# A two-layer graph attention kernel with a residual norm: second-layer affine one unit later, residual and last norm two units later, projections over three PSUM banks

## The chip, the cores and the metric

The kernel runs on one core of a Trainium2 chip. The metric is the device time of one execution in microseconds (us), the median of three runs. Engines: PE is TensorE's matmul side, PEld its weight load, DVE is VectorE, ACT is ScalarE, POOL is GpSimd, and SP (SyncE) issues every DMA.

## What is computed

64 graphs of 128 nodes with 384 features pass through two attention layers; then the input is added and each node's row is normalised. For each layer, cut to what matters:

```python
for l in range(2):
    m_left, m_right, h_lin = h @ W_left[l].T, h @ W_right[l].T, h @ W_lin[l].T + b_lin[l]
    u_left, u_right = (h @ m.swapaxes(1, 2) / sqrt(384) for m in (m_left, m_right))
    u = u_left * triu(adj, k=0) + u_right * swapaxes(triu(adj, k=1), 1, 2)
    e = exp(u) * adj
    ctx = (e / (e.sum(2) + 1e-10)) @ h_lin
    h = relu((ctx - mean) / (std + 1e-3) * ln_a[l] + ln_b[l])
out = layernorm(x + h)      # eps 1e-5
```

## The kernel before

**Tiling.** Four graphs make a group; there are 16 groups (`NG`), and a group in one layer is a unit, 32 in all (`NU`). `layer_of(k)` and `group_of(k)` say what unit k is: apart from the ends, an odd unit works on layer 0 of a group and an even one on layer 1 of the group before it. `step(k)` is written out once for each engine, and the order of the calls in it is the order of that engine's queue; nothing reorders it. Engines meet through counting semaphores: `need(engine, semaphore, count)`.

**One unit on PE.** All products are made in three passes, high by high, high by low and low by high parts, by `product3`. Unit k runs `values(0..2)` (h @ W_lin into the two banks `ps_v`), `projection(0..5)` (h @ W_left and W_right, 9 matmuls of 512 columns each, into the two banks `ps_n`), with `context(0..3)` of the unit before between the first four (e times the values, into the single bank `ps_c`), then `values(3)` and `scores` (into `ps_u`). `projection(o)` writes bank o % 2, so it waits until `n_low(o - 2)` has been read out of it: `need(pe, dve_nlo, 6 * k + o - 1)`. The last scores need all six `n_low`.

**ACT and DVE beside it.** For each projection ACT makes `n_hi` (`n_high`), and DVE subtracts it from the same bank for `n_lo` (`n_low`). For each context ACT copies `ps_c` to `c_sb` (`c_copy`) and DVE takes `stats`. After the fourth come `aggregate` and `layernorm_scalars` (gain, shift). DVE also makes `v_bias`, the masked scores (`masked`, which gives `um` and `ex`), and the next unit's inputs: in an even unit `x_turn` and `h_split` of the x of a later group, in an odd unit `h_turn` and `h_split` of the layer 0 result, which SP has shuffled by 16 DMAs (`shuffle_h`).

**Layer 1's end, before the change.** Layer 1 of a group is unit n (even). In unit n + 1 (odd) its context is normalised: at the end of that unit `centre` and `affine` of graphs 0 and 1 on DVE, `normalize` of 2 and 3 on ACT and their `affine` (two multiplies and adds by a1_bc, b1_bc) on POOL. In unit n + 2 (even) DVE adds x and takes statistics (`residual`, in place in `c_sb`, then `bn_stats` into fbn), `final_scalars` and `final_shift`, and ACT writes `y_out` (`final_apply`). `final_of(k)` gives the group for which unit k does this.

**Buffers.** `c_sb[0]` holds the contexts of layer 1, `c_sb[1]` those of layer 0. `t_bank`, `x_bank` and `c_bank` are banks of PSUM that transposes and the last contexts borrow; `ps_t` serves only them. Units 1 and 30 (`late`) turn h by transposes on PE instead of the shuffle.

Of the kernel before, what the change touches and what calls it, by code (L numbers as in the profile page):

```python
# [14 lines left out]
def gnn_resnorm_kernel(nc, x, adj, w_left, w_right, w_lin, b_lin, ln_a, ln_b, out):  # L15
# [15 lines left out]
    G = 4  # L31
# [18 lines left out]
    with ExitStack() as ctx:  # L50
# [58 lines left out]
        ps_n = [bank(f"ps_n{i}") for i in range(2)]  # L109
        ps_u = [bank(f"ps_u{i}") for i in range(2)]  # L110
        ps_c = bank("ps_c")
        ps_t = bank("ps_t")

        t_bank = [ps_t, ps_c, ps_v[1]]
        x_bank = [ps_t, ps_c, ps_n[1]]
        wlin_bank = [ps_u + [ps_n[0]], [ps_c] + ps_v]

        def c_bank(q, k):

            return ps_c if k < NU or q % 2 == 0 else ps_t  # L120
# [142 lines left out]
        def _(sp):  # L263
# [32 lines left out]
            def shuffle_h(k):  # L296

                g = group_of(k + 1)
                first = unit_of(g, 0)
                sp.wait_ge(dve_norm, 2 * g + 2)  # L300
                sp.wait_ge(act_norm, 2 * (first + 1))
# [43 lines left out]
            for k in range(2, NU + 1):  # L345
                if k % 2:
# [4 lines left out]
                    continue  # L351
                g = final_of(k)
                if g is not None and g + 1 < NG - 2:
                    load_xres(g + 1)
                if (k + 2) // 2 + 2 < NG + 2:
                    load_x((k + 2) // 2 + 2)
                if this_shuffles(k + 1):
                    shuffle_h(k + 1)
# [13 lines left out]
        def _(pe):  # L372
# [16 lines left out]
            def step(k):  # L389
# [70 lines left out]
                def transposes(c):  # L460
# [3 lines left out]
                    dst = t_bank[c]  # L464
                    if c == 1:
                        need(pe, act_c, 4 * k)
                    if c == 2:
                        need(pe, dve_vb, 4 * (k + 1))
                    for q in range(G):
                        if c == 0:  # L470
                            if q < 2:
                                need(pe, dve_norm, 2 * g + q + 1)
                            else:
                                need(pe, act_norm, 2 * first + q - 1)
                        last = nc.tensor.transpose(dst[:, q * P:(q + 1) * P],
                                                   columns(c_sb[first % 2][:, q, 0:H], c), ident[:, :])
# [71 lines left out]
        def _(act):  # L548
# [13 lines left out]
            def step(k):  # L562
# [22 lines left out]
                def c_copy(q):  # L585
                    need(act, pe_c, 4 * (k - 1) + q + 1)
                    nc.scalar.activation(c_sb[pb][:, q, :], c_bank(q, k)[:, 0:HV], ACT.Copy)\
                        .then_inc(act_c, 1)

                def n_high(o):  # L590
# [4 lines left out]
                                         ps_n[o % 2][:, :].rearrange("p (q i) -> p q i", q=G),  # L595
# [9 lines left out]
                def final_apply(q, g):  # L605
                    need(act, dve_fshift, g + 1)
                    if g < NG - 1 and q == 0:
                        need(act, d_out, 16 * (g + 1))
                    nc.scalar.activation(out_buf(g)[:, q, :], c_sb[unit_of(g, 1) % 2][:, q, 0:H], ACT.Identity,
# [84 lines left out]
                v_high(2)  # L694
                n_high(0)
                if before:
                    c_copy(0)
                if late(k):
                    v_high(3)
# [3 lines left out]
                from_x = not late(k) and layer_of(k + 1) == 0  # L703
                if from_x:
                    h_next(0)
# [3 lines left out]
                if from_x:  # L709
                    h_next(1)  # L710
                if this_shuffles(k):
                    h_next(0)
                    h_high(0)
# [3 lines left out]
                if from_x:  # L717
                    h_next(2)
                if this_shuffles(k):
                    h_next(1)  # L720
                    h_high(1)
                if before and late(k):
                    normalize(2)
                n_high(4)
                if before and late(k):
                    normalize(3)
                if this_shuffles(k):
                    h_next(2)
                    h_high(2)
# [5 lines left out]
                if late(k):  # L735
                    for c in range(KC):
                        h_next(c)
                    h_high(2)
                else:
                    if before:  # L740
                        normalize(2)
                        normalize(3)
                    v_high(3)
                if final is not None:
                    for q in range(G):
                        final_apply(q, final)
# [7 lines left out]
        def _(dve):  # L754
# [12 lines left out]
            def step(k):  # L767
# [4 lines left out]
                final = final_of(k)  # L772

# [21 lines left out]
                def n_low(o):  # L795
# [3 lines left out]
                                            ps_n[o % 2][:, :].rearrange("p (q i) -> p q i", q=G),  # L799
# [32 lines left out]
                def centre(q):  # L832
                    if q == 0:
                        need(dve, dve_mv, 4 * k)
                        if normed == 0:
                            dve.wait_ge(d_small, 16 * 4)
                    c = c_sb[pb][:, q, 0:H]
# [9 lines left out]
                def residual(q, g):  # L847
# [11 lines left out]
                    nc.vector.scalar_tensor_tensor(z, z, 0.0, x_of[:, q, :], ALU.max, ALU.add)\  # L859
                        .then_inc(dve_y, 1)  # L860
                    need(dve, dve_y, 4 * g + q + 1)
                    nc.vector.bn_stats(fbn[:, q, :], z).then_inc(dve_fbn, 1)
# [9 lines left out]
                def final_apply(q, g):  # L872
                    nc.vector.tensor_scalar(out_buf(g)[:, q, :], c_sb[unit_of(g, 1) % 2][:, q, 0:H],
# [53 lines left out]
                if k == NU - 1:  # L927
# [10 lines left out]
                    for q in range(KC):  # L938
                        centre(q)
# [6 lines left out]
                if k == NU:  # L946
# [12 lines left out]
                    centre(0)  # L959
                    centre(1)  # L960
# [11 lines left out]
                if before:  # L972
                    masked(0)
                v_bias(0)
                if before:
                    masked(1)
                v_bias(1)
                if k == 0:
                    w_lo_part(0, 0, c_sb[1][:, 0:KC, 0:H])
                    w_lo_part(0, 1, y_out[:, 0:KC, :])  # L980
                if final is not None:
                    residual(0, final)
                v_bias(2)
                if final is not None:
                    residual(1, final)
                if late(k):
                    n_low(0)
# [26 lines left out]
                if this_shuffles(k):  # L1014
                    n_low(0)
                    stats(0)
                    n_low(1)
                    stats(1)
                    h_turn(0)
# [4 lines left out]
                    h_split(0)  # L1024
# [4 lines left out]
                    h_split(1)  # L1029
                    n_low(4)  # L1030
                    layernorm_scalars()
                    h_split(2)
                    n_low(5)
                    v_bias(3)
                    for q in range(2):
                        centre(q)
                    for q in range(2):
                        affine(q, normed)
                    return
                g = group_of(k + 1)  # L1040
                x_turn(g, 0)
                n_low(0)
                if before:
                    stats(0)
                if final is not None:
                    residual(2, final)
                x_turn(g, 1)
# [3 lines left out]
                if final is not None:  # L1051
                    residual(3, final)
                    final_scalars(final)
                h_split(0)
# [4 lines left out]
                h_split(1)  # L1059
# [4 lines left out]
                h_split(2)  # L1064
                if final is not None:
                    final_shift(final)
# [7 lines left out]
                n_low(5)  # L1074
                v_bias(3)
# [16 lines left out]
        def _(pool):  # L1092
            def step(k):
# [4 lines left out]
                final = final_of(k)  # L1098

# [83 lines left out]
                v_low(2)  # L1183
                if late(k):
# [9 lines left out]
                if last_layer:  # L1194
                    affine(2, normed)
                    affine(3, normed)
# [42 lines left out]
```

## Time and profile before

| | |
|---|---|
| median of 3 runs | 875.44 us (874.93 to 875.53) |
| the profiled execution | 875.09 us |
| its span, first to last instruction | 873.4 us |
| PE busy | 827.8 us, 95% |
| DVE, ACT, POOL busy | 677.3 us (78%), 486.3 us (56%), 404.8 us (46%) |
| mean granted TensorE clock | 0.991 of full |

The profiled execution is within 0.35 us of the median and can stand for it; 1.7 us lie outside its span. A busy PE is one with a matmul in flight. Its matmuls overlap, so where rows of PE are read, the distance from one start to the next tells more than a duration.

### The profile page before, as it was taken

What the parts mean: (1) busy time and instruction counts of PE and PEld (TensorE: products, weight loads), DVE (VectorE), ACT (ScalarE), POOL (GpSimd) and SP (SyncE); (2) the same over time, 40 slices, a digit from 0 to 9 for tenths busy, and PEclk for the clock granted to TensorE, in tenths of its full rate; (3) what the DMA queues carried; (4) which work ended last, traced back from release to release, by engine and by line L of the source; (5) the groups of instructions that cost most, each with busy time, mean ns of one, the idle gap of its engine ahead of it and who ended that gap; (6) DMA issues with size and microseconds to landing.
All of it is one profiled execution on the core that took longest, in us unless ns stands there. A gap on an engine that the chain in (4) does not pass through costs nothing.

```text
span 873.4 us, 13335 instructions
## 1 busy us (share of the span) xinstructions
PE 827.8 (95%) x4492; PEld 739.1 (85%) x4492; DVE 677.3 (78%) x1375; ACT 486.3 (56%) x853; POOL 404.8 (46%) x407
## 2 busy tenths in 40 slices
PE   8999999999999999999999999999999999999990
PEld 7888889888898887888888898888988988899880
DVE  5666695977959688695977959789596987958777
ACT  5545654566465565655556455565655656455633
POOL 2323463634637344364534637345364534636234
PEclk9999999999999999999999999999999999999996
DMA  8701215033150422305033150422405123140001
GB/s 239 191 23 41 44 40 131 13 92 78 37 121 13 103 68 72 86 22 142 19 89 81 38 121 14 102 68 62 97 13 129 41 84 73 38 121 1 26 12 72
DMA packets 126434, 62.34 MB, mean 71 GB/s; under 512 B 98976, under 2 KB 126112, under 8 KB 126368
## 3 DMA queue, kind: packets, MB, share of 16 engines
q1 hardware_dynamic: 126368, 61.50, 28.1%
q8 instruction: 36, 0.59, 0.3%
q14 instruction: 30, 0.25, 0.1%
HBM read 37.88 MB, written 12.58 MB: 58 GB/s over the span
## 4 chain that ended last, share of the span: by engine, by line
PE 46%; DVE 24%; POOL 15%; issue 7%; ACT 7%; DMA 1%; SPq 0%; POOLq 0%; ACTq 0%; DVEq 0%
PE ps_n L375 8%; PE ps_n L377 7%; PE ps_n L376 7%; DVE n_lo L798 5%; POOL v_lo L1115 4%; DVE hT_lo L898 4%; PE ps_v L375 4%; PE ps_v L377 4%; PE ps_v L376 4%; POOL c_sb L1137 4%; PE ps_u L375 3%; POOL ex L1102 3%; PE ps_u L377 3%; PE ps_u L376 3%; DVE bn L805 3%
## 5 line engine op out<-in xcount | busy, mean ns | idle before, releaser
L1115 POOL TENSOR_TENSOR v_lo<-vb,v_hi 128x384 fp32r<-128x384 f32 x128 | 137.9, 1078 | 122.8 <-ACT v_hi L582 122.8
L594 ACT ACTIVATE n_hi<-ps_n 128x512 fp32r<-128x512 f32 x192 | 114.1, 594 | 143.4 <-PE ps_n L377 143.4
L798 DVE TENSOR_TENSOR n_lo<-ps_n,n_hi 128x512 fp32r<-128x512 f32 x192 | 130.6, 680 | 79.4 <-ACT n_hi L594 79.2
L1127 POOL TENSOR_TENSOR std<-mv,half 128x4 f32<-128x4 f32 x32 | 39.1, 1223 | 204.8 <-DVE mv L813 204.8
L375 PE MATMUL ps_n<-hT_hi,wL_hi 128*128 128x512 f32 x288 | 114.2, 397 | 17.9 <-DVE n_lo L798 17.7
L375 PE MATMUL ps_v<-wlinT_hi,hT_hi 128*128 128x384 f32 x384 | 129.4, 337 | 1.7 <-DVE vb L792 1.5
L377 PE MATMUL ps_v<-wlinT_hi,hT_lo 128*128 128x384 f32 x384 | 128.8, 335 | 0.0
L376 PE MATMUL ps_v<-wlinT_lo,hT_hi 128*128 128x384 f32 x384 | 128.6, 335 | 0.0
L375 PE MATMUL ps_u<-n_hi,hT_hi 128*128 128x256 f32 x384 | 110.2, 287 | 4.6 <-DVE n_lo L798 4.6
L377 PE MATMUL ps_n<-hT_hi,wL_lo 128*128 128x512 f32 x288 | 113.2, 393 | 0.0
L376 PE MATMUL ps_n<-hT_lo,wL_hi 128*128 128x512 f32 x288 | 113.2, 393 | 0.0
L375 PE MATMUL ps_n<-hT_hi,wR_hi 128*128 128x512 f32 x288 | 113.0, 392 | 0.1
L377 PE MATMUL ps_n<-hT_hi,wR_lo 128*128 128x512 f32 x288 | 112.6, 391 | 0.0
L376 PE MATMUL ps_n<-hT_lo,wR_hi 128*128 128x512 f32 x288 | 112.3, 390 | 0.0
L376 PE MATMUL ps_u<-n_lo,hT_hi 128*128 128x256 f32 x384 | 108.4, 282 | 0.0
L377 PE MATMUL ps_u<-n_hi,hT_lo 128*128 128x256 f32 x384 | 108.4, 282 | 0.0
L792 DVE TENSOR_TENSOR vb<-ps_v,b_bc 128x384 f32<-128x384 f32 x128 | 70.5, 551 | 44.7 <-PE ps_v L377 38.9
L582 ACT ACTIVATE v_hi<-vb 128x384 fp32r<-128x384 f32 x128 | 66.5, 520 | 46.9 <-DVE vb L792 44.9
L375 PEld LDWEIGHTS ps_n<-hT_hi,wL_hi 128*128 128x128 f32 x288 | 54.1, 188 | 31.2 <-DVE n_lo L798 22.2
L375 PEld LDWEIGHTS ps_u<-n_hi,hT_hi 128*128 128x128 f32 x384 | 73.1, 190 | 7.8 <-DVE n_lo L798 7.7
L1102 POOL TENSOR_TENSOR ex<-ex,adjT 128x256 f32<-128x256 f32 x64 | 54.3, 849 | 53.2 <-ACT ex L570 53.2
L375 PEld LDWEIGHTS ps_v<-wlinT_hi,hT_hi 128*128 128x128 f32 x384 | 72.2, 188 | 4.4 <-DVE vb L792 2.2
(121 smaller groups left out, 1852.3 us busy)
## 6 DMA issues: line engine op xcount, KB each, us to landing
x_in<-in_x_dram SPq DMA_DIRECT2D x60, 192.0 KB, 3.8
out_dram<-y_out SPq DMA_DIRECT2D x15, 768.0 KB, 4.1
x_res<-in_x_dram SPq DMA_DIRECT2D x14, 768.0 KB, 4.5
h_full<-c_sb SPq DMA_DIRECT2D x224, 48.0 KB, 2.0
adjT<-in_adj_dram SPq DMA_DIRECT2D x64, 64.0 KB, 3.2
adj_in<-in_adj_dram SPq DMA_DIRECT2D x16, 256.0 KB, 2.7
x_in<-in_x_dram SPq DMA_DIRECT2D x3, 768.0 KB, 4.3
c_sb<-in_L_gnn_W_left_dram SPq DMA_DIRECT2D x2, 576.0 KB, 6.9
```

The costliest lines, as they stand in the source:

```text
L375: nc.tensor.matmul(dst, s_hi, m_hi, start=first, stop=False)
L376: nc.tensor.matmul(dst, s_hi, m_lo, start=False, stop=False)
L377: return nc.tensor.matmul(dst, s_lo, m_hi, start=False, stop=last)
L582: nc.scalar.activation(v_hi[n % 2][:, q, 0:H], vb[:, q % 2, :], ACT.Copy)\
L594: nc.scalar.activation(n_hi[:, ch, :, side, :], ps_n[o % 2][:, :].rearrange("p (q i) -> p q i", q=G), ACT.Copy).then_inc(act_nhi, 1)
L792: nc.vector.tensor_tensor(vb[:, q % 2, :], ps_v[q % 2][:, 0:H], b_bc[:, layer_of(n), :], ALU.add).then_inc(dve_vb, 1)
L798: nc.vector.tensor_tensor(n_lo[:, ch, :, side, :], ps_n[o % 2][:, :].rearrange("p (q i) -> p q i", q=G), n_hi[:, ch, :, side, :].bitcast(F32),
L898: nc.vector.tensor_tensor(lo, src, hi.bitcast(F32), ALU.subtract).then_inc(dve_tlo, 1)
L1102: nc.gpsimd.tensor_tensor(ex[:, p], ex[:, p], adjT[normed % 2][:, 2 * p:2 * p + 2, :], ALU.mult).then_inc(pool_e, 1)
L1115: nc.gpsimd.tensor_tensor(v_lo[n % 2][:, q, 0:H], vb[:, q % 2, :], v_hi[n % 2][:, q, 0:H].bitcast(F32), ALU.subtract)\
L1127: nc.gpsimd.tensor_tensor(std[:, :], mv[:, :, 1], half[:, :], ALU.pow)\
L1137: nc.gpsimd.tensor_tensor(z, z, a1_bc[:, :], ALU.mult).then_inc(pool_za, 1)
```

## The change

Four things change together.

1. `ps_t` is dropped and `ps_n` gets a third bank. `projection(o)` writes bank o % 3 and waits for `n_low(o - 3)`. Transposes and the last contexts borrow `ps_n[0]` and `ps_n[2]`.
2. `affine_of(k)`: graphs 0 and 1 are centred and scaled on DVE in the even unit n + 2, between its first three `v_bias`; POOL's `affine` of 2 and 3 comes there behind `v_low(2)`, ahead of `power_std` and `v_low(3)`.
3. `final_of(k)`: `residual`, `final_scalars`, `final_shift` and `final_apply` come in the odd unit n + 3. `residual` writes `y_out` instead of `c_sb`; `final_apply` works in place there. Each `c_copy(q)` of that unit waits for the same unit's `residual(q)`.
4. In DVE's queue both `masked` come ahead of `v_bias(0)`, and the `h_split`s and `x_turn`s take other places; SP issues the shuffle ahead of the x loads, and `load_xres` and the output in odd units.

Units 31 and 32 and their order of work on DVE, ACT and POOL stay as they were.

```diff
-        ps_n = [bank(f"ps_n{i}") for i in range(2)]
+        ps_n = [bank(f"ps_n{i}") for i in range(3)]
...
-        ps_t = bank("ps_t")
-
-        t_bank = [ps_t, ps_c, ps_v[1]]
-        x_bank = [ps_t, ps_c, ps_n[1]]
+        t_bank = [ps_n[0], ps_c, ps_v[1]]
+        x_bank = [ps_n[2], ps_c, ps_n[1]]
...
         def final_of(k):
 
-            return group_of(k - 2) if k >= 2 and layer_of(k - 2) == 1 else None
+
+            if k == NU - 2 or k == NU:
+                return group_of(k - 2)
+            return group_of(k - 3) if k % 2 and 5 <= k < NU - 1 else None
+
+        def affine_of(k):
+
+            return group_of(k - 2) if k % 2 == 0 and 4 <= k < NU else None
...
+        def summed(g):
+
+            return y_out if g < NG - 2 else c_sb[unit_of(g, 1) % 2]
...
-                    need(pe, dve_nlo, 6 * k + o - 1)
+                    need(pe, dve_nlo, 6 * k + o - 2)
                     for c in range(KC):
-                        last = product3(ps_n[o % 2][:, :],
+                        last = product3(ps_n[o % 3][:, :],
...
                 def c_copy(q):
                     need(act, pe_c, 4 * (k - 1) + q + 1)
+                    if final is not None and k % 2:
+                        need(act, dve_y, 4 * final + q + 1)
...
+                if scaled is not None:
+                    affine(2, scaled)
+                    affine(3, scaled)
                 if late(k):
                     v_low(3)
...
-                if last_layer:
-                    affine(2, normed)
-                    affine(3, normed)
```

The rest of the diff is order. First DVE in an even unit (4 to 28), from the second `v_bias` to the third `n_low`; before:

```order
L792 TENSOR_TENSOR vb<-ps_v1,b_bc 128x384
L859 SCALAR_TENSOR_TENSOR c_sb0<-c_sb0,x_res 128x384
L862 BN_STATS fbn<-c_sb0 128x6
...
L798 TENSOR_TENSOR n_lo<-ps_n1,n_hi 128x4x128
L805 BN_STATS bn<-c_sb1 128x6
L859 SCALAR_TENSOR_TENSOR c_sb0<-c_sb0,x_res 128x384
L862 BN_STATS fbn<-c_sb0 128x6
L867 BN_AGGR fmv<-fbn 128x2 x4
L869 TENSOR_SCALAR fvar<-fmv 128x4
L898 TENSOR_TENSOR hT_lo1<-x_in1,hT_hi1 128x512
L910 STREAM_TRANSPOSE x_in1<-x_in1 128x512
L798 TENSOR_TENSOR n_lo<-ps_n0,n_hi 128x4x128
```

and now, the same stretch:

```order
L828 TENSOR_TENSOR vb<-ps_v1,b_bc 128x384
L875 SCALAR_TENSOR_TENSOR c_sb0<-c_sb0,mv,a1_bc 128x384
L881 SCALAR_TENSOR_TENSOR c_sb0<-c_sb0,gain,b1_bc 128x384
...
L834 TENSOR_TENSOR n_lo<-ps_n1,n_hi 128x4x128
L841 BN_STATS bn<-c_sb1 128x6
L950 STREAM_TRANSPOSE x_in1<-x_in1 128x512
L834 TENSOR_TENSOR n_lo<-ps_n2,n_hi 128x4x128
```

Between the second and the third `n_low` stood the residual of graph 3, its scalars, a split and a turn; now a turn alone is left, and the third `n_low` reads a third bank.

ACT in an odd unit (5 to 29), from the third `n_high` to the sixth; before:

```order
L594 ACTIVATE n_hi<-ps_n 128x4x128
L587 ACTIVATE c_sb<-ps_c 128x386
L635 ACTIVATE h_full<-h_full,b_col,a_col 128x512
L643 ACTIVATE hT_hi<-h_full 128x512
L594 ACTIVATE n_hi<-ps_n 128x4x128
L587 ACTIVATE c_sb<-ps_c 128x386
L635 ACTIVATE h_full<-h_full,b_col,a_col 128x512
L643 ACTIVATE hT_hi<-h_full 128x512
L594 ACTIVATE n_hi<-ps_n 128x4x128
L635 ACTIVATE h_full<-h_full,b_col,a_col 128x512
L643 ACTIVATE hT_hi<-h_full 128x512
L594 ACTIVATE n_hi<-ps_n 128x4x128
```

and now:

```order
L608 ACTIVATE n_hi<-ps_n 128x4x128
L601 ACTIVATE c_sb<-ps_c 128x386
L623 ACTIVATE y_out<-y_out,fshift,rstd 128x384 x2
L649 ACTIVATE h_full<-h_full,b_col,a_col 128x512
L608 ACTIVATE n_hi<-ps_n 128x4x128
L601 ACTIVATE c_sb<-ps_c 128x386
L657 ACTIVATE hT_hi<-h_full 128x512
L649 ACTIVATE h_full<-h_full,b_col,a_col 128x512
L608 ACTIVATE n_hi<-ps_n 128x4x128
L657 ACTIVATE hT_hi<-h_full 128x512
L649 ACTIVATE h_full<-h_full,b_col,a_col 128x512
L608 ACTIVATE n_hi<-ps_n 128x4x128
```

Two of the four `final_apply` stand ahead of the fourth `n_high`, and each of the three copies to hT_hi now stands one projection later.

## Rows read from the trace of the kernel before

**Rows 1.** The page, busy time, its share of the span, and instructions.
```profile
PE 827.8 (95%) x4492; PEld 739.1 (85%) x4492; DVE 677.3 (78%) x1375; ACT 486.3 (56%) x853; POOL 404.8 (46%) x407
```
**Rows 2.** Windows, odd and even unit: us, PE, PEld, DVE, ACT, POOL busy; clock, DMA.
```profile
298.92:324.55 25.63, 25.34 (x140) 22.88 (x139) 19.01 (x36) 15.45 (x26) 11.51 (x12) 1.00 0.31 75
324.55:351.60 27.05, 25.68 (x141) 22.60 (x140) 22.93 (x51) 14.70 (x27) 13.88 (x14) 1.00 0.28 66
```
**Rows 3.** Waits of PE: us in total, times, longest us.
```profile
PE ps_n L375 <- DVE n_lo L798: 17.7, 13, 1.4
PE ps_u L375 <- DVE n_lo L798: 4.6, 15, 0.5
```
**Rows 4.** Timeline of PE, even unit: start us, us, ... [idle before <-releaser].
```profile
333.69 0.39 PE L377 MATMUL ps_n<-hT_hi,wR_lo 128*128 128x512 f32 x1
334.08 0.41 PE L375 MATMUL ps_c<-v_hi,e_hi 128*128 128x386 f32 x1
...
339.70 0.34 PE L377 MATMUL ps_c<-v_hi,e_lo 128*128 128x386 f32 x1
341.41 0.53 PE L375 MATMUL ps_n<-hT_hi,wL_hi 128*128 128x512 f32 x1 [1.36 <-DVE n_lo L798]
```
**Rows 5.** Timeline of PE, end of the odd unit.
```profile
321.01 0.28 PE L377 MATMUL ps_u<-n_hi,hT_lo 128*128 128x256 f32 x1
321.58 0.38 PE L375 MATMUL ps_u<-n_hi,hT_hi 128*128 128x256 f32 x1 [0.29 <-DVE n_lo L798]
```
**Rows 6.** Timeline of DVE, even unit.
```profile
336.48 0.64 DVE L798 TENSOR_TENSOR n_lo<-ps_n,n_hi 128x512 fp32r<-128x512 f32 x1
...
337.52 0.54 DVE L859 SCALAR_TENSOR_TENSOR c_sb<-c_sb,x_res 128x384 f32<-128x384 f32 x1
...
338.68 0.38 DVE L867 BATCH_NORM_AGGREGATE fmv<-fbn 128x2 f32<-128x6 f32 x4
...
339.93 0.86 DVE L910 STREAM_TRANSPOSE x_in<-x_in 128x512 f32<-128x512 f32 x1
340.70 0.66 DVE L798 TENSOR_TENSOR n_lo<-ps_n,n_hi 128x512 fp32r<-128x512 f32 x1
```
**Rows 7.** Timeline of DVE, odd unit.
```profile
306.49 0.69 DVE L798 TENSOR_TENSOR n_lo<-ps_n,n_hi 128x512 fp32r<-128x512 f32 x1 [2.16 <-ACT n_hi L594]
...
318.26 0.65 DVE L818 SCALAR_TENSOR_TENSOR den<-std,den 128x4 f32<-128x4 f32 x1
...
319.15 1.00 DVE L824 SCALAR_TENSOR_TENSOR shift<-mv,gain 128x4 f32<-128x4 f32 x1
...
320.84 0.68 DVE L798 TENSOR_TENSOR n_lo<-ps_n,n_hi 128x512 fp32r<-128x512 f32 x1
...
322.96 2.51 DVE L844 SCALAR_TENSOR_TENSOR c_sb<-c_sb,gain,b_bc 128x384 f32<-128x384 f32 x2
```
**Rows 8.** Timeline of POOL, odd unit.
```profile
318.85 1.29 POOL L1148 TENSOR_TENSOR mask<-adj_in,side_of 128x512 f32<-128x512 f32 x1
```
**Rows 9.** Timeline of ACT, odd unit and end of the even one.
```profile
318.24 0.91 ACT L643 ACTIVATE hT_hi<-h_full 128x512 fp32r<-128x512 f32 x1
319.06 0.58 ACT L594 ACTIVATE n_hi<-ps_n 128x512 fp32r<-128x512 f32 x1
...
348.61 2.49 ACT L609 ACTIVATE y_out<-c_sb,fshift,rstd 128x384 f32<-128x384 f32 x4
```
**Rows 10.** Timeline of DVE and of PE, start of unit 1.
```profile
39.44 0.68 DVE L779 TENSOR_TENSOR um<-ps_u,mask 128x512 f32<-128x512 f32 x1
...
40.53 0.55 DVE L792 TENSOR_TENSOR vb<-ps_v,b_bc 128x384 f32<-128x384 f32 x1
...
39.58 0.45 PE L375 MATMUL ps_v<-wlinT_hi,hT_hi 128*128 128x384 f32 x1 [1.32 <-DVE vb L792]
```
**Rows 11.** Timelines of SP and DVE: a shuffle issued, and its first reader.
```profile
347.74 10.27 SPq L306 DMA_DIRECT2D h_full<-c_sb  x16
...
362.86 1.60 DVE L904 STREAM_TRANSPOSE h_full<-h_full 128x512 f32<-128x512 f32 x2
```

More of the change, by code:

```diff
@@ L350, in _ @@
                         load_adj((k + 1) // 2 + 2)
[L351 to L358, printed above, removed]
+                    if g is not None:
+                        load_xres(g + 1)
+                else:
+                    if this_shuffles(k + 1):
+                        shuffle_h(k + 1)
+                    if (k + 2) // 2 + 2 < NG + 2:
+                        load_x((k + 2) // 2 + 2)
                 if g is not None:
@@ L694, in step @@
                 v_high(2)
+                if late(k):
+                    n_high(0)
+                    c_copy(0)
+                    v_high(3)
+                    n_high(1)
+                    c_copy(1)
+                    n_high(2)
+                    c_copy(2)
+                    n_high(3)
+                    c_copy(3)
+                    normalize(2)
+                    n_high(4)
+                    normalize(3)
+                    n_high(5)
+                    for c in range(KC):
+                        h_next(c)
+                    h_high(2)
+                    if final is not None:
+                        for q in range(G):
+                            final_apply(q, final)
+                    return
+                if this_shuffles(k):
+                    n_high(0)
+                    c_copy(0)
+                    n_high(1)
+                    c_copy(1)
+                    n_high(2)
+                    c_copy(2)
+                    if final is not None:
+                        final_apply(0, final)
+                        final_apply(1, final)
+                    h_next(0)
+                    n_high(3)
+                    c_copy(3)
+                    h_high(0)
+                    h_next(1)
+                    n_high(4)
+                    h_high(1)
+                    h_next(2)
+                    n_high(5)
+                    h_high(2)
+                    if final is not None:
+                        final_apply(2, final)
+                        final_apply(3, final)
+                    v_high(3)
+                    normalize(2)
+                    normalize(3)
+                    return
                 n_high(0)
@@ L697, in step @@
                     c_copy(0)
-                if late(k):
-                    v_high(3)
+                h_next(0)
                 n_high(1)
@@ L702, in step @@
                     c_copy(1)
-                from_x = not late(k) and layer_of(k + 1) == 0
-                if from_x:
-                    h_next(0)
+                h_next(1)
                 n_high(2)
@@ L716, in step @@
                     c_copy(3)
[L717 to L723, printed above, removed]
-                n_high(4)
[L725 to L729, printed above, removed]
+                h_next(2)
+                n_high(4)
                 n_high(5)
@@ L734, in step @@
                     w_hi_parts(1, [c_sb[1][:, 0:KC, 0:H], y_out[:, 0:KC, :]])
[L735 to L746, printed above, removed]
+                if before:
+                    normalize(2)
+                    normalize(3)
+                v_high(3)
             act.wait_ge(dve_const, 1)
@@ L938, in step @@
                     for q in range(KC):
[L939 removed]
+                        centre(q, normed)
                     n_low(5)
@@ L973, in step @@
                     masked(0)
+                    masked(1)
                 v_bias(0)
[L975 to L985, printed above, removed]
-                if late(k):
+                if late(k):
+                    if scaled is not None:
+                        for q in range(2):
+                            centre(q, scaled)
+                        for q in range(2):
+                            affine(q, scaled)
+                    v_bias(1)
+                    if final is not None:
+                        residual(0, final)
+                    v_bias(2)
+                    if final is not None:
+                        residual(1, final)
                     n_low(0)
@@ L1014, in step @@
                 if this_shuffles(k):
+                    if final is not None:
+                        residual(0, final)
+                    v_bias(1)
+                    if final is not None:
+                        residual(1, final)
+                    v_bias(2)
+                    if final is not None:
+                        residual(2, final)
+                        residual(3, final)
+                        final_scalars(final)
                     n_low(0)
@@ L1018, in step @@
                     stats(1)
+                    if final is not None:
+                        final_shift(final)
                     h_turn(0)
@@ L1028, in step @@
                     adj_turn()
-                    h_split(1)
+                    h_split(0)
                     n_low(4)
                     layernorm_scalars()
-                    h_split(2)
+                    h_split(1)
                     n_low(5)
                     v_bias(3)
[L1035 to L1038, printed above, removed]
+                    h_split(2)
                     return
+                if scaled is not None:
+                    centre(0, scaled)
+                    affine(0, scaled)
+                v_bias(1)
+                if k == 0:
+                    w_lo_part(0, 0, c_sb[1][:, 0:KC, 0:H])
+                    w_lo_part(0, 1, y_out[:, 0:KC, :])
+                if scaled is not None:
+                    centre(1, scaled)
+                    affine(1, scaled)
+                v_bias(2)
                 g = group_of(k + 1)
                 x_turn(g, 0)
+                x_turn(g, 1)
                 n_low(0)
@@ L1058, in step @@
                     stats(2)
-                h_split(1)
+                h_split(0)
                 n_low(3)
@@ L1063, in step @@
                     aggregate()
-                h_split(2)
-                if final is not None:
-                    final_shift(final)
+                h_split(1)
                 if k == 0:
@@ L1074, in step @@
                 n_low(5)
+                h_split(2)
                 v_bias(3)
```

55 lines of the change are left out of this document (26 added, 29 removed).

## The prediction

> **What bounds the kernel now.** I read the page's busy times first: PE is busy for 95% of the span, DVE for 78%, ACT and POOL for about half [rows 1]. So PE sets the pace, and the change adds and takes no matmul. Whatever it gives must come out of the stretches in which PE waits for somebody. The two windows, each from the first values matmul of a unit to that of the next, say where these are: the odd unit takes 25.63 us and PE is busy for 25.34 of them, the even one takes 27.05 us with 25.68 busy [rows 2]. Two units cost 52.68 us, and the even one is the longer by 1.42 although it has the same matmuls.
>
> The list of waits names the cause [rows 3]: 13 times in the run a projection waited for an `n_low`, 17.7 us in all, and 15 times a score did, 4.6 us in all. Thirteen is the number of even units 4, 6, ... 28, those that have a `residual` in them. The timeline of PE shows one of them [rows 4]: the last matmul of `context(3)` starts at 339.70 and the first of `projection(4)` at 341.41. Two context matmuls start 0.18 apart when nothing holds them, so 341.41 - 339.70 - 0.18 = 1.53 us are lost, a little more than the 1.36 of idle time that the row shows, because the matmuls overlap. The first matmul behind the stall also takes 0.53 us instead of 0.39, which adds about 0.13. In the same unit `context(1)` starts 0.38 behind the projection matmul in front of it instead of 0.23: 0.15 lost [rows 4]. The third loss lies in the odd unit: two score matmuls 0.57 apart instead of 0.12, where the last `n_low` is late [rows 5]; with its slow first matmul that is 0.55.
>
> Everything else in a pair of units is matmuls at their own pace: 52.68 - 1.81 - 0.55 = 50.3 us. A kernel with no wait left would gain 2.36 us a pair.
>
> **The stall of 1.53 us.** With two banks `projection(4)` needs `n_low(2)`, which starts at 340.70 and takes 0.66: it ends at 341.36, and PE goes on 0.05 later [rows 4, 6]. The edit takes this away twice over.
>
> With a third bank `projection(4)` needs `n_low(1)`, done at 336.48 + 0.64 = 337.12 [rows 6], against the 339.88 at which PE wants to start. `projection(5)` then needs `n_low(2)`; it starts nine matmuls of some 0.23 later, at 341.9, after the 341.36 of the old order. The bank alone removes the stall.
>
> The new order alone would too. From the start of `n_low(1)` to that of `n_low(2)` DVE now spends 340.70 - 336.48 = 4.22 us. A turn, which has 0.77 from its start to the next [rows 6], the `n_low` and one stats remain between them, under 2 us. `n_low(2)` then waits only for ACT.
>
> **The 0.15 at `context(1)`.** It waits for `c_copy(0)`, as all contexts share one bank, and ACT was late since the unit began late on DVE and POOL: the affines of the unit before ran on into it, DVE's until 325.47, almost 1 us past the unit's start at 324.55 [rows 2, 7]. These are gone from that place. I take the 0.15 as gained.
>
> **The odd unit's 0.55.** `n_low(5)` starts at 320.84 [rows 7]. It is not late for want of a bank, and its data were there: `n_hi` started at 319.06 and took 0.58 [rows 9]. DVE was late. In the new order there stand before it, behind the adjacency's turn, one `h_split`, `n_low(4)`, the scalars and one more `h_split`: the same number of the same kinds as before. (The split that stood earlier, in DVE's slack, now comes after `n_low(5)`.) Two of the three scalars take 0.65 and 1.00 us there for 128x4 numbers, and the second ends at 320.15, just where POOL's mask ends, 318.85 + 1.29 = 320.14 [rows 7, 8]. Both masks keep their place. So I keep this stall at 0.55. Bounds: it goes altogether if DVE comes 0.5 us earlier (0), and it grows by what ACT or DVE comes later.
>
> ACT is the one to fear there. Ahead of `n_high(5)` it now has two `final_apply` more, at 2.49 / 4 = 0.62 each, and one `h_high` less, at 319.06 - 318.24 = 0.82 [rows 9]. The balance is +0.42 us: `n_high(5)` ends at 320.06 instead of 319.64, still 0.8 before DVE comes to it at 320.84 [rows 7].
>
> **The eight operations that move within DVE.** The four affine operations of DVE leave the end of the odd unit and go between the first three `v_bias` of the even one; the four residuals, each with its statistics, go to the front of the odd unit. In the odd unit DVE was idle for 2.16 us before the first `n_low` and this is one of several such pauses [rows 7]; the window counts 25.63 - 19.01 = 6.6 us of idle time in it against 4.1 in the even unit [rows 2]. A residual and its statistics take 338.68 - 337.52 = 1.16 us, so four cost 4.6 and with the aggregates 5.0 [rows 6]; the affines that leave are 2.51 and two `centre` of about the 0.54 of a residual, 3.6 [rows 6, 7]. The odd unit gets 1.4 us more to do and the even one as much less. Both fit. I price the moves at nothing; the cover is this idle time. If it were gone, each microsecond by which DVE then comes late to `n_low(5)` costs PE one.
>
> Here the trace shows a contention: two DVE affines took 2.51 us, 1.25 each, while POOL ran its own; a residual, which reads two tensors from SBUF as well, took 0.54 with POOL idle [rows 6, 7]. So a moved operation costs up to 0.7 more. Eight of them are at most 5.6 us a pair, spread over two stretches with 10.7 us of slack. The Trainium skill, "SBUF — State Buffer", section "SBUF: two separate sides", says that a DVE operation with two SBUF inputs and a GpSimd one exclude each other for the whole instruction. By that rule the lengthened scalars beside the mask are no accident, and the trace agrees to 0.01 us (320.15 against 320.14); it speaks against this change, which puts more such operations beside POOL's, and the second rival is its price.
>
> POOL's four affine operations now follow `v_low(2)`. POOL was busy for 13.88 us of the even unit's 27.05 [rows 2], and what follows them, the square root for the scalars, comes at the unit's end. No cost.
>
> **DMA.** A shuffle issues its 16 transfers from 347.74 for 10.27 us, until 358.0; its first reader starts at 362.86 and has no wait [rows 11]. Its release moves with the unit's end, and the x loads now come behind it. `load_xres` and the output in odd units have a whole pair of units of time. No cost.
>
> **The start.** In unit 1 DVE is still splitting weights, and PE waits there for the first `v_bias` [rows 10]. The second `masked` now comes ahead of it: 40.53 - 39.44 = 1.09 us, once. The last units keep their order: nothing.
>
> **The sum.** 13 x (1.53 + 0.13 + 0.15) = 23.5 us gained, 1.1 lost, 22.4 net. The profiled execution took 875.09, so 852.7; the median of the runs is 0.35 higher: **853.0 us**, 2.6% less. A difference of under 0.2%, 1.8 us, could not be told from none.
>
> **Rivals.**
> - *The odd stall goes too* (DVE's 0.5 us come back, as the unit before ends earlier): another 14 x 0.55 = 7.7 us (units 3 to 29; the fifteenth such wait is unit 31's), so 845.3. Against it: DVE is held beside the masks, whose place does not change. 8%.
> - *The port takes part of it back.* DVE and POOL hold each other up in the odd unit's front, where residuals meet `v_low`, `e_low` and `times_adj`. Four residuals at 0.7 more are 2.8 us; of them about 2.1 are covered by the pause of 2.16 [rows 7], and 0.7 reach `n_low(5)`: 14 x 0.7 = 10 us, so 863. For it: POOL's queue there is dense. Against it: after the third `n_low` DVE waits for ACT again. 16%.
> - *ACT's queue turns it over.* The first `final_apply` waits for fshift, that for POOL's power, that for the last residual; behind it wait `h_next(0)`, `n_high(3)` and `c_copy(3)`, and DVE's turn stands behind fshift too. If this chain comes more than 1.8 us (the gain of a pair) late at the fourth `n_low`, the kernel is slower: at 2.4 us it loses 0.6 a pair, 13 x 0.6 + 1 = 9 us, 884. For it: four engines in a row. Against it: the last residual has to be done before the first `n_low` in DVE's queue, and the first `final_apply` is wanted by ACT only after the third `n_high`, two projections later. 5%.
> - *Nothing comes of it*: the projection waits on as before, for a hidden reason such as a count that is one off. The count fell by one with the bank, so 875 to 876. 3%.
>
> **Numbers.** The forecast has 68%, by itself 850 to 857. With the odd stall gone below and the port above, 846 to 863 should hold the time 8 times in 10. Faster by over 0.2%: 0.92; within: 0.03; slower: 0.05.
>
> **What would show it.** Right: no wait of `ps_n` for `n_low` in even units, which last 25.3 us; odd ones 25.6 with the score's wait still at 0.29; PE about 97% busy; in unit 1 the wait for vb 2.4 us instead of 1.32. Wrong: odd units above 26 us, a wait of ps_c for ACT, `residual` rows at 1.2 us, or h_full turned late.

## The result, and the profile after

The changed kernel takes 853.21 us (median of 4, 850.95 to 853.71) against 875.18 before: the ratio of the means is 0.9744, 95% interval 0.9726 to 0.9763. The forecast was 853.0. The profiled execution took 852.78 with a span of 851.1.

The waits of PE, in total, times and longest, answer to [rows 3]:

```profile
PE ps_u L385 <- DVE n_lo L834: 4.3, 14, 0.5
PE ps_v L385 <- DVE vb L828: 3.8, 3, 2.9
```

The wait of the projections for `n_low`, 17.7 us in 13 times, is gone. That of the scores is nearly what it was: 4.3 us in place of 4.6, as unit 3 no longer has it. The wait for a `v_bias`, 1.3 us at its longest in the kernel before, is now 2.9. The windows, again from unit to unit (odd, even, odd, even), answer to [rows 2]:

```profile
243.23:268.90 25.67, 25.38 (x140) 22.93 (x139) 23.00 (x48) 17.25 (x30) 12.13 (x12) 1.00 0.43 96
268.90:293.94 25.04, 25.04 (x140) 22.83 (x139) 19.77 (x39) 12.15 (x23) 12.74 (x13) 1.00 0.15 50
293.94:319.61 25.67, 25.38 (x141) 22.92 (x140) 23.00 (x48) 17.25 (x30) 12.12 (x12) 1.00 0.45 98
319.61:344.66 25.05, 25.05 (x141) 22.85 (x140) 19.77 (x39) 12.15 (x23) 12.76 (x13) 1.00 0.15 48
```

The even unit fell from 27.05 to 25.05 us, and PE is busy in all of it; the odd one stayed, 25.63 and 25.67. DVE's load has changed sides: 23.00 us in the odd unit (19.01 before), 19.77 in the even one (22.93 before). A pair costs 50.71 us in the windows. Over the whole run, from the wait in unit 5 (164.51 us) to that in unit 29 (772.94), twelve pairs took 608.43 us, 50.70 each.

The odd unit's stall is where it was. PE first, then DVE, in the timelines:

```profile
316.06 0.28 PE L387 MATMUL ps_u<-n_hi,hT_lo 128*128 128x256 f32 x1
316.63 0.39 PE L385 MATMUL ps_u<-n_hi,hT_hi 128*128 128x256 f32 x1 [0.29 <-DVE n_lo L834]
```

```profile
309.82 0.69 DVE L834 TENSOR_TENSOR n_lo<-ps_n,n_hi 128x512 fp32r<-128x512 f32 x1 [1.08 <-ACT n_hi L608]
...
313.31 0.64 DVE L854 SCALAR_TENSOR_TENSOR den<-std,den 128x4 f32<-128x4 f32 x1
...
314.20 1.01 DVE L860 SCALAR_TENSOR_TENSOR shift<-mv,gain 128x4 f32<-128x4 f32 x1
...
315.90 0.68 DVE L834 TENSOR_TENSOR n_lo<-ps_n,n_hi 128x512 fp32r<-128x512 f32 x1
```

The idle time and the two long scalars are those of [rows 5, 7] to 0.01 us. Note the first row, the fourth `n_low`: DVE stood still for 1.08 us, waiting for ACT's fourth `n_hi`, and was late for the sixth `n_low` all the same.

The start of unit 1 is the place that went otherwise than forecast. PE, then DVE:

```profile
36.88 0.34 PE L387 MATMUL ps_v<-wlinT_hi,hT_lo 128*128 128x384 f32 x1
40.08 0.67 PE L385 MATMUL ps_v<-wlinT_hi,hT_hi 128*128 128x384 f32 x1 [2.86 <-DVE vb L828]
40.55 0.53 PE L386 MATMUL ps_v<-wlinT_lo,hT_hi 128*128 128x384 f32 x1
40.87 0.53 PE L387 MATMUL ps_v<-wlinT_hi,hT_lo 128*128 128x384 f32 x1
```

```profile
37.94 0.68 DVE L815 TENSOR_TENSOR um<-ps_u,mask 128x512 f32<-128x512 f32 x1
38.66 0.90 DVE L820 TENSOR_TENSOR ex<-um 128x256 f32<-128x256 f32 x1
39.48 1.01 DVE L828 TENSOR_TENSOR vb<-ps_v,b_bc 128x384 f32<-128x384 f32 x2
```

The second masked sum took 0.90 us beside POOL's product with adj, where it had 0.45, so the `v_bias` came later than the 1.09 of the `um` and `ex` rows alone. And after the pause the matmuls start 0.32 us apart, eight times, where they had been 0.175 apart. In windows of 4 us around it (sixth column from the left of the engines' times: granted clock):

```profile
34.00:38.00 4.00, 3.22 (x19) 2.90 (x18) 3.96 (x5) 1.63 (x2) 1.96 (x1) 1.00 0.37 83
38.00:42.00 4.00, 1.92 (x6) 1.92 (x7) 2.46 (x5) 1.97 (x5) 2.06 (x3) 0.77 1.21 287
42.00:46.00 4.00, 4.00 (x18) 3.54 (x17) 0.56 (x1) 1.32 (x3) 3.57 (x5) 0.81 0.49 93
```

The granted clock is the 0.77 and the 0.81: part of each of the last two windows ran at the lower of its two levels, 1.2 GHz instead of 2.4, after PE had stood for about 3 us.

### The profile page after: what moved, and what is told of

It is laid out like the page before. It is cut to its first block, busy times and chain, and to the rows that moved or that the text cites. A ratio compares the mean times of both kernels' runs of the same rounds, so it can differ in the third digit from the quotient of the medians.

```text
span 851.1 us, 13375 instructions
## 1 busy us (share of the span) xinstructions
PE 821.1 (96%) x4492; PEld 743.7 (87%) x4492; DVE 689.4 (81%) x1375; ACT 476.1 (56%) x853; POOL 396.4 (47%) x407
## 4 chain that ended last, share of the span: by engine, by line
PE 79%; DVE 11%; issue 4%; ACT 4%; POOL 0%; POOLq 0%; ACTq 0%; DVEq 0%
PE ps_n L387 12%; PE ps_n L385 12%; PE ps_n L386 12%; PE ps_v L385 7%; PE ps_v L387 7%; PE ps_v L386 7%; PE ps_u L385 5%; PE ps_u L387 4%; PE ps_u L386 4%; DVE n_lo L834 3%; PE ps_c L387 2%; PE ps_c L386 2%; PE ps_c L385 2%; ACT y_out L623 2%; DVE hT_lo L938 2%
## 5 line engine op out<-in xcount | busy, mean ns | idle before, releaser
L1169 POOL TENSOR_TENSOR v_lo<-vb,v_hi 128x384 fp32r<-128x384 f32 x128 | 133.6, 1044 | 159.8 <-ACT v_hi L594 159.8
L1156 POOL TENSOR_TENSOR ex<-ex,adjT 128x256 f32<-128x256 f32 x64 | 51.9, 810 | 75.4 <-ACT ex L582 75.4
L815 DVE TENSOR_TENSOR um<-ps_u,mask 128x512 f32<-128x512 f32 x64 | 44.2, 691 | 44.8 <-PE ps_u L387 44.8
```

The lines of the kernel that those rows point to most:

```text
L815: nc.vector.tensor_tensor(um[:, p].rearrange("p q s i -> p (q s i)"), ps_u[p][:, :], mask[g % 2][:, 2 * p:2 * p + 2].rearrange("p q s i -> ...
L1156: nc.gpsimd.tensor_tensor(ex[:, p], ex[:, p], adjT[normed % 2][:, 2 * p:2 * p + 2, :], ALU.mult).then_inc(pool_e, 1)
L1169: nc.gpsimd.tensor_tensor(v_lo[n % 2][:, q, 0:H], vb[:, q % 2, :], v_hi[n % 2][:, q, 0:H].bitcast(F32), ALU.subtract)\
```

## The experiments

Times are medians. Ratios are of means and stand against the kernel before on the same chip, which took 874.86 to 875.22 us there. Where a run is set against the changed kernel, that kernel's median of 853.21 is meant; its four runs spread over 2.8 us, so a difference of under 1 us says nothing without the traces.

**bank_only.** The kernel before, with the bank alone:

```diff
-        ps_n = [bank(f"ps_n{i}") for i in range(2)]
+        ps_n = [bank(f"ps_n{i}") for i in range(3)]
...
-                    need(pe, dve_nlo, 6 * k + o - 1)
+                    need(pe, dve_nlo, 6 * k + o - 2)
```

> The kernel before, with the third projection bank and nothing else. The prediction's own reading (either edit alone removes the stall of 1.53 us): 13 x 1.66 = 21.6 us less, 853.6. A second reading: DVE is without a pause from 333.58 on in the even unit of the kernel before, and its sixth n_low ends at 347.68; a PE that was not held at the fifth projection would ask for it with its last scores at 324.55 + 22.16 = 346.71. Then the bank only moves the stall from the projection to the scores, where about 1.0 us stays: 13 x 0.65 = 8.5 us less, 866.7, with a wait of ps_u for n_lo of some 0.9 us in even units. Order alone decides everything (the bank hides nothing): 875.

863.9 us, ratio 0.9873 (0.9859 to 0.9888). No projection waits for an `n_low` any more, as the prediction said, but its conclusion that the bank alone is worth the whole stall falls. The stall has moved on to the scores of the same unit:

```profile
342.91 0.28 PE L376 MATMUL ps_u<-n_hi,hT_lo 128*128 128x256 f32 x1
343.83 0.39 PE L374 MATMUL ps_u<-n_hi,hT_hi 128*128 128x256 f32 x1 [0.64 <-DVE n_lo L799]
```

0.92 - 0.12 = 0.80 us lost there and 0.10 behind it, where 1.66 had gone at the projection: 0.76 gained a pair, 13 times that is 9.9 us, of the 11.0 measured against the same chip's 874.86. (Of the rest, 0.9 lies ahead of unit 1, where executions differ by as much without any change; see the balance below.) DVE's sixth `n_low` starts at 343.09 in this kernel, and DVE has no pause of over 0.21 us from 330.25 on. The bank let PE run ahead of the late engine; it made that engine no earlier.

**order_only.** The changed kernel, with two projection banks and `ps_t`:

```diff
-        ps_n = [bank(f"ps_n{i}") for i in range(3)]
+        ps_n = [bank(f"ps_n{i}") for i in range(2)]
...
-                    need(pe, dve_nlo, 6 * k + o - 2)
+                    need(pe, dve_nlo, 6 * k + o - 1)
```

> The changed kernel with two projection banks and ps_t as before. If the order is what counts, the third n_low comes 2 us or more before the fifth projection asks for it, and the time is that of the changed kernel within 1 us, 852.5 to 854.5. If the bank counts, a wait of ps_n for n_lo comes back: up to 13 x 1.5 = 20 us more, 873.

854.03 us, 0.9762 (0.9746 to 0.9778). The order, and with it all that moves between the units, gives all but about 1 us. The list of waits has one entry for that, once in the run and in unit 0, at 19.64 us:

```profile
PE ps_n L386 <- DVE n_lo L833: 0.9, 1, 0.9
```

**start_order and start_unit1.** In units 1 and 2, or in unit 1 only (`k > 1` and `k == 1` in place of `k > 2` and `k <= 2`), the second `masked` is behind the first `v_bias` again:

```diff
-                if before:
-                    masked(0)
-                    masked(1)
+                if before:
+                    masked(0)
+                if before and k > 2:
+                    masked(1)
                 v_bias(0)
+                if before and k <= 2:
+                    masked(1)
```

> The changed kernel, with the second masked behind the first v_bias again in units 1 and 2 only. The start theory: in unit 1 PE waited 2.86 us for vb instead of 1.32, then ran nine matmuls 0.32 apart instead of 0.175 at a granted clock of about half, and in unit 2 it waited 0.70 more; 1.5 + 1.7 + 1.0 = 4.2 us come back, 849.0, with no matmuls 0.32 apart. If only the masked itself counts (the prediction's 1.09): 852.1. If the slow matmuls belong to the stall of 1.3 us as well: 851.

> The changed kernel with the second masked behind the first v_bias in unit 1 only. If the loss at the start is the sum of unit 1's pause, the slow matmuls behind it and unit 2's wait, the first two come back (1.5 + 1.7 = 3.2) and unit 2's wait of 0.7 stays: 850.0. If unit 2's wait came only from unit 1's lateness: 849.0, as in start_order.

848.69 us, 0.9700 (0.9686 to 0.9715), and 850.09, 0.9715 (0.9702 to 0.9728). So the place of the second `masked` in these two units cost 4.5 us by the medians, and not 1.1. The traces, with the scatter ahead of unit 1 left out, say 4.1: unit 1 takes 31.20 us in the changed kernel and 28.10 in start_order, unit 2 26.40 and 25.39. In unit 2 DVE was late too, with the splits of the transposed h. In start_order PE waits 1.33 us in unit 1 and the clock stays whole:

```profile
38.00:42.00 4.00, 2.67 (x14) 2.45 (x14) 3.40 (x7) 2.20 (x5) 3.12 (x5) 1.00 1.11 301
```

**split_late.** The odd unit's second `h_split` behind the sixth `n_low`:

```diff
                     layernorm_scalars()
-                    h_split(1)
                     n_low(5)
+                    h_split(1)
                     v_bias(3)
```

> The changed kernel, with the second h_split of the odd unit behind the sixth n_low instead of ahead of it. If the odd unit's stall is DVE's queue, n_low(5) comes 0.76 us earlier, and 13 x 0.55 = 7.2 us go: 846.0, odd units 25.1 us. If the sixth n_low then waits for ACT (n_hi ends 0.46 us ahead of the next place in DVE's queue), still no stall. If the stall only moves to the next unit's values, which need that split: 853.

845.76 us, 0.9665 (0.9651 to 0.9679), 7.45 less than the changed kernel. The stall is gone from the list of waits but for the one of unit 31.

**mask_small.** From the third group on POOL's masks are cut down to two columns, so that most of the masking is left out:

```diff
-                        tri = side_of[:, side:side + 1, :].to_broadcast([P, G, P])
-                        nc.gpsimd.tensor_tensor(mask[g % 2][:, :, side, :], a[:, :, :], tri, ALU.mult)\
+                        w = P if g < 2 else 2
+                        tri = side_of[:, side:side + 1, 0:w].to_broadcast([P, G, w])
+                        nc.gpsimd.tensor_tensor(mask[g % 2][:, :, side, 0:w], a[:, :, 0:w], tri, ALU.mult)\
```

> The changed kernel, in which POOL's two mask operations write only the first two columns of each graph from the third group on (so most of the masks there are those of an earlier group: that part of the masking is left out). DVE's queue is as it was. If DVE is held by POOL's masks (port theory): the two long scalars of the odd unit fall from 0.64 and 1.01 us to about 0.16 each, n_low(5) starts 1.3 us earlier, as soon as its n_hi is there, and the odd unit's stall goes: 13 x 0.55 = 7.2 us less, 846.0. If these scalars are long for another reason (latency of the operation before): 853.2 and the same durations.

846.51 us, 0.9673 (0.9660 to 0.9687). DVE's timeline in an odd unit:

```profile
312.58 0.15 DVE L854 SCALAR_TENSOR_TENSOR den<-std,den 128x4 f32<-128x4 f32 x1
312.76 0.18 DVE L858 RECIPROCAL gain<-den 128x4 f32<-128x4 f32 x1
312.98 0.16 DVE L860 SCALAR_TENSOR_TENSOR shift<-mv,gain 128x4 f32<-128x4 f32 x1
```

The two scalars of 0.64 and 1.01 us need 0.15 and 0.16 when POOL's masks are short, so 1.34 us of DVE in each odd unit are waiting for POOL; the reciprocal between them, with one input, takes 0.18 in both kernels. The odd unit falls to 25.12 us. The Trainium skill, "SBUF — State Buffer", section "SBUF: two separate sides", states this exclusion for DVE operations with two SBUF inputs beside a GpSimd one that reads SBUF. These rows agree with it; others do not. In the changed kernel a split with two SBUF inputs takes 0.81 us, no more than the others (0.84 in the mean), although POOL's power, which also reads SBUF, had started before it:

```profile
311.55 1.01 POOL L1181 TENSOR_TENSOR std<-mv,half 128x4 f32<-128x4 f32 x1 [7.66 <-DVE mv L849]
311.99 0.81 DVE L938 TENSOR_TENSOR hT_lo<-h_full,hT_hi 128x512 fp32r<-128x512 f32 x1
```

Why this pair does not hold each other up, no run here shows.

**pool_end.** POOL's affines back at the end of the odd unit:

```diff
-                if scaled is not None:
-                    affine(2, scaled)
-                    affine(3, scaled)
...
                 if not late(k):
                     v_low(3)
+                if last_layer:
+                    affine(2, normed)
+                    affine(3, normed)
```

> The changed kernel with POOL's affine of graphs 2 and 3 back at the end of the odd unit; DVE's half stays in the even unit. If the place of POOL's half matters: POOL then runs until some 3 us into the even unit, its first product with adj starts late, c_copy(0) comes late, and the wait of the second context (0.15 us) comes back or grows: 13 x 0.15 to 13 x 0.5, 855 to 860. If it is hidden either way: 853.2 within 0.8.

853.38 us, 0.9750 (0.9736 to 0.9763): the same as the changed kernel. POOL does come later, as its timeline shows,

```profile
322.19 0.87 POOL L1193 TENSOR_TENSOR c_sb<-c_sb,b_bc 128x384 f32<-128x384 f32 x1
323.01 1.05 POOL L1156 TENSOR_TENSOR ex<-ex,adjT 128x256 f32<-128x256 f32 x1
```

where the product with adj starts at 323.01, 3.06 us behind the unit's start, against 0.80 in the changed kernel. `c_copy(0)` comes 1.04 us later by it (8.70 against 7.66 us behind the unit's start), and the second context, which waits for that copy, starts at 9.35 in both. So POOL's half of the move is worth nothing that could be measured, and the 0.15 at `context(1)` is gone without it (the even unit takes 25.08 us, against 25.05 in the changed kernel).

**final_later.** The first two `final_apply` behind the fourth `n_high`:

```diff
-                    if final is not None:
-                        final_apply(0, final)
-                        final_apply(1, final)
                     h_next(0)
                     n_high(3)
                     c_copy(3)
+                    if final is not None:
+                        final_apply(0, final)
+                        final_apply(1, final)
                     h_high(0)
```

> The changed kernel, with the first two final_apply of the odd unit behind n_high(3) and c_copy(3) instead of ahead of h_next(0). Unit 3 of the changed kernel has no final_apply, its fourth n_low comes 0.57 us earlier against PE than in units 5 to 29, and it has no stall, though DVE's queue from there on is the same. ACT theory: n_high(3) then waits only for PE, n_low(3) starts some 0.45 us earlier, the masks with it, and the stall of 0.55 shrinks to about 0.1: 13 x 0.45 = 5.9 us less, 847.3. DVE's queue alone (the prediction's reading): 853.2.

856.46 us, 0.9786 (0.9772 to 0.9799), 3.2 slower than the changed kernel: neither of the two expected. DVE's timeline shows why:

```profile
310.63 0.69 DVE L834 TENSOR_TENSOR n_lo<-ps_n,n_hi 128x512 fp32r<-128x512 f32 x1 [0.64 <-ACT n_hi L608]
...
314.50 0.69 DVE L834 TENSOR_TENSOR n_lo<-ps_n,n_hi 128x512 fp32r<-128x512 f32 x1 [0.61 <-ACT n_hi L608]
```

The fourth `n_low` comes 0.47 us earlier against the unit's start (15.41 us for 15.88), but the fifth now waits for ACT and comes 0.51 later. At their old place the two `final_apply`, 1.2 us, had delayed the fourth `n_high` by only 0.48 (15.26 against 14.78), since ACT would have waited for PE in the rest; at the new one they delay the fifth by 0.78 (18.66 against 17.88).

**final_end.** All four behind `h_high(2)`:

```diff
-                    if final is not None:
-                        final_apply(0, final)
-                        final_apply(1, final)
                     h_next(0)
...
                     if final is not None:
-                        final_apply(2, final)
-                        final_apply(3, final)
+                        for q in range(G):
+                            final_apply(q, final)
```

> The changed kernel, with all four final_apply of the odd unit behind h_high(2), where the last two stand. In final_later n_low(3) did start 0.47 us earlier against PE, but ACT had then 1.2 us more ahead of its fifth n_high and DVE waited there 0.61 for it. Here nothing is put ahead of a later n_high. If ACT's place is the cause: the odd unit's stall shrinks by 0.45 as in unit 3, 847.3. If the fourth n_high's place is not what holds DVE's queue, but the masks' place alone (they do not move): 853.2. If v_high(3), now as late as before but behind four, comes late for its context: more than 853.2.

847.44 us, 0.9685 (0.9671 to 0.9698). This is as expected if ACT's place is the cause: no wait of the scores is left in the list but unit 31's, and the odd unit takes 25.21 us, against 25.66 in the changed kernel and 25.11 in split_late. The odd unit's stall is the sum of two delays, ACT's before the fourth `n_low` and POOL's masks before the sixth. To shorten POOL's takes all of the 0.55, ACT's 0.45 of it.

**both_orders and three_orders.** start_order with split_late; and that with the first `v_bias` ahead of both `masked` in unit 1, and in unit 31

```diff
-                    for q in range(KC):
-                        centre(q, normed)
-                    n_low(5)
+                    centre(0, normed)
+                    n_low(5)
+                    centre(1, normed)
+                    centre(2, normed)
```

> start_order and split_late together. If their gains lie in different stretches, they add: 853.2 - 4.5 - 7.4 = 841.3 us. If one needs the other's slack: 844 to 846.

> As both_orders, and in unit 1 the first v_bias also comes ahead of the first masked, and in unit 31 n_low(5) ahead of the second and third centre. The start: the wait of 1.33 us in unit 1 falls by the 1.06 of a masked. The end: the 0.7 us before the first score of unit 31 go, if the last chain follows PE. Together 839.5; if the end hangs on DVE, 840.3; if unit 1 only gets late elsewhere, 841.

841.55 us, 0.9620 (0.9607 to 0.9633), and 841.12, 0.9614 (0.9601 to 0.9627). The first two gains add: 4.5 + 7.4 = 11.9, measured 11.7. The third edit gave what can't be told from nothing. PE's wait in unit 1 fell from 1.35 to 0.27 us, and unit 1 from 28.12 to 27.58; the wait of unit 31's scores went, and unit 31 fell from 22.79 to 22.10. But behind them came waits for POOL, 2.5 and 0.5 us at the last contexts, where both_orders has one of 1.7 for ACT, and 0.3 in unit 1:

```profile
PE ps_c L385 <- POOL v_lo L1175: 2.5, 1, 2.5
PE ps_c L385 <- POOL e_lo L1168: 0.8, 2, 0.5
```

## Why the prediction held, and where it did not

The total held to 0.2 us, and that closely only by luck: the gains were under-priced by 1.9 us, the start by 3.0, and the stretch ahead of unit 1, which the change does not shorten, gave 1.0 in the profiled pair.

**PE sets the pace, and the even unit's stalls go.** Right. Forecast 13 x 1.81 = 23.5 us. The pair went from 52.62 (130.94 to 762.40 us, twelve pairs) to 50.70: 13 x 1.92 = 25.0. The size was off by 0.11 a pair, and the contexts hold it. The prediction counted 0.15 at `context(1)`; by `context(3)` PE was 0.26 us later than in the changed kernel. 0.07 of that lies right behind the 0.15, where the first context matmul is slow too (0.41 us instead of 0.34 [rows 4]), and 0.04 behind the next context.

**"The edit takes this away twice over."** Half wrong. The order does it alone (order_only, 854.03); the bank alone gives 0.76 of the 1.66 us a pair (bank_only, 863.9), since it lifts the first wait behind which DVE is late and not DVE's lateness. The prediction asked only whether `projection(5)` would be free, and not whether the scores, the next to want an `n_low`, would be. Which of the moves in the order brings DVE in time is not separated further, but for POOL's half of the affines (pool_end): it is not needed.

**The odd unit's 0.55 stays.** Right in the result, and in the mask as the holder of the two scalars (mask_small). But of ACT the prediction asked only whether `n_high(5)` would be in time. It was, and not even 0.42 later: 20.15 us behind the unit's start, 20.16 before. The operation that mattered was `n_high(3)`. The `h_split` that stood before the fourth `n_low` is gone, which would have let it come earlier, at 15.42 us behind the unit's start as in unit 3. Two `final_apply` ahead of `n_high(3)` used that up: 15.88, where the kernel before has 15.90. Unit 3, with no `final_apply`, has no stall, and final_end shows that the same holds for the other odd units. So the stall stayed at its old size by an accident, for which the prediction had no argument.

**The moved operations cost nothing.** Right for the steady units, though by little. The contention rose: a residual takes 646 ns in the mean, where 540 had been read beside an idle POOL, and POOL's e_lo takes 938 where before it had 738:

```profile
L899 DVE SCALAR_TENSOR_TENSOR y_out<-c_sb,x_res 128x384 f32<-128x384 f32 x56 | 36.2, 646 | 0.9 <-POOL c_sb L1193 0.9
L1162 POOL TENSOR_TENSOR e_lo<-ex,e_hi 128x256 fp32r<-128x256 f32 x64 | 60.0, 938 | 1.6 <-ACT e_hi L587 1.6
```

The rival that put a price on this contention (863) did not come, for two reasons. It took 0.7 us for each residual, and 0.1 was measured; all 87 operations of DVE in a pair together take 42.77 us, against 41.94 for as many before. And two pauses lie in the unit's front, not one. The first `n_low` starts 1.17 us later than before, 8.77 us behind the unit's start instead of 7.60; the second is in its place again, with 0.30 us of pause left of 1.45. Before, and now:

```profile
309.10 0.69 DVE L798 TENSOR_TENSOR n_lo<-ps_n,n_hi 128x512 fp32r<-128x512 f32 x1 [1.45 <-ACT n_hi L594]
```

```profile
304.16 0.69 DVE L834 TENSOR_TENSOR n_lo<-ps_n,n_hi 128x512 fp32r<-128x512 f32 x1 [0.30 <-ACT n_hi L608]
```

The odd unit got more to do than the 1.4 us of the prediction, 4.0 by the windows; in part because DVE, free of the affines, now takes the first `masked` of the next unit before that unit begins.

**The start, 1.09 us.** Wrong in size: 4.1 by the traces, 4.5 by the medians. The term left out three things: that the masked sum itself takes 0.45 us more beside POOL, which makes PE's pause 1.5 us longer and not 1.1; the lower clock behind the longer pause, 1.6 us; and unit 2, 1.0 us. The profile before had shown the place of the loss; what it could not show was that matmuls 0.32 us apart would follow.

**The balance.** The two profiled executions, in us, each unit from its first values matmul to that of the next:

| stretch | before | changed | gained |
|---|---|---|---|
| ahead of unit 1 | 34.97 | 33.93 | 1.04 |
| unit 1 | 28.09 | 31.20 | -3.11 |
| unit 2 | 25.37 | 26.40 | -1.03 |
| unit 3 | 25.65 | 25.22 | 0.43 |
| the even units 4 to 28 | 350.63 | 325.61 | 25.02 |
| the odd units 5 to 29 | 333.50 | 333.55 | -0.05 |
| units 30 and 31 | 49.45 | 49.44 | 0.01 |
| the rest | 25.73 | 25.75 | -0.02 |
| span | 873.4 | 851.1 | 22.3 |

The 1.04 ahead of unit 1 is within the scatter and is not counted as a gain: in the traces of the changed kernel and its variants unit 1 begins between 33.57 and 35.02 us. Without it the profiled pair would show 21.3 of the 22.4 forecast.

## What to carry to other kernels

An extra bank or buffer pays in full only if the slow engine is in time at the next place where it is asked; find that place before the bank is priced. An order that suits the steady units has to be read once more at the ends, where other engines are late, for there a reorder that is free elsewhere can stop PE. Where the engine that is late waits 1 us for a third one earlier in the same unit, that third engine's queue is a second place to mend: here it gave 5.8 us (final_end), the late engine's own order 7.4 (split_late).

## What the runs showed of the hardware

A pause of PE of 3.0 us (idle 2.86) was followed by a granted clock of 0.77 and 0.81 in the next two windows of 4 us, with matmuls of 384 columns 0.32 us apart instead of 0.175. A pause of 1.5 us (idle 1.33) at the same place, in the kernel before and in start_order, left the clock at 1.00 and only the first matmul slow. Twelve traces agree (in the thirteenth, three_orders, there is hardly a pause): seven have the longer pause, and from its end to unit 1's first context they take 5.10 to 5.34 us; five have the shorter one, and take 3.75 to 3.78. The clock did not always fall at once: in order_only the first seven matmuls behind the pause still ran at full pace, and the slow ones followed. So 1.3 to 1.6 us were lost behind the longer pause, about as much as the 1.5 by which it was longer.
